# A new split of the rows over the cores, and another order of the first two chunks' K, in a transformer block on 8 cores

### What is the reference?

```python
xn = layernorm(x)
q, k, v = xn @ Wq + bq, xn @ Wk + bk, xn @ Wv + bv          # 16 heads of 128
w = softmax(q k^T / sqrt(128) + causal mask)
attn = (w v) @ Wo + bo
g = softmax(xn @ Wr^T), kept for the two best of 32, scaled to sum 1
ffn = sum over s, r of g[s] (xn @ U[s])[r] V[s, r] * (0.9 + 0.2 g . sigmoid(attr @ Wa))
out = x + attn + ffn
```

### What does the change do?

- Block 0 goes from the third core of a sequence to the first, block 46 from the third to the last, and block 56 from the last to the third: the first core owns 31 blocks, the third 10 (47 to 56), the last 8 (46 and 57 to 63). Chunks of a list that isn't a multiple of four are cut anew, so that none has one block.
- K of the first two chunks is ordered by column blocks: the first chunk's two first ones, the second chunk's two first ones, and then in turns. The 16 transposes of the second chunk come in one piece behind the first chunk's eighth group, with copies by ScalarE in place of VectorE.
- Wk and Wq come from DRAM in groups of 128 columns, laid out by group; the first four groups of Wk have a DMA and a semaphore each. The second chunk's rows are issued behind eight groups of Wk. The bias of V is loaded later.
- ScalarE runs one Ln ahead of the first row.
- The last block of the output is stored in four pieces.
- The place is two bits, tested one inside the other.

```diff
-OWN = [list(range(1, 31)), list(range(31, 46)), [0, *range(46, 56)], list(range(56, 64))]
+OWN = [list(range(31)), list(range(31, 46)), list(range(47, 57)), [46, *range(57, 64)]]
...
+PAIRS = [[0, 3], [1, 2]]
+KORDER = [(0, 0), (0, 1), (1, 0), (1, 1), (0, 2), (1, 2), (0, 3), (1, 3)]
...
+        def split(n):
+            return [4] * (n // 4 - (n % 4 == 1)), [[], [3, 2], [2], [3]][n % 4]
+        (kv, kvr), (q, qr) = split(b), split(self.n)
+        self.sub = kv[:6] + kvr + kv[6:] + q + qr
...
-        units = [("K", 0, *sets(1)), ("K", 1, 0, 0), ("V", 0, 0, 0), ("V", 1, *sets(2))]
+        units = [("V", 0, 0, 0), ("V", 1, *sets(2))]
...
+        for x in range(32):
+            c, cb = KORDER[x // 4]
+            self.groups.append(("K", c, cb * 4 + x % 4, range(16, 32) if x == 7 else range(0)))
...
-            for cb in range(NVC):
-                E.dma_start(out=bvb(cb), in_=bv_i[:, cb * 512:(cb + 1) * 512]).then_inc(s_bv, 16)
...
+            for x, (c, b) in enumerate(KORDER):
+                k_store(c, b)
+                if x == 3:
+                    for cb in range(NVC):
+                        E.dma_start(out=bvb(cb), in_=bv_i[:, cb * 512:(cb + 1) * 512]
+                                    ).then_inc(s_bv, 16)
+            own_store(0)
...
-                E.wait_ge(s_e2, 2 * NVC * (i + 1))
-                E.dma_start(out=out[i * 128:(i + 1) * 128, :], in_=xout(i)
-                            ).then_inc(s_out[i % NXR], 16)
+                nw = NVC if i == P.n - 1 else 1
+                w = D // nw
+                for x in range(nw):
+                    E.wait_ge(s_e2, 2 * (NVC * i + NVC // nw * (x + 1)))
+                    E.dma_start(out=out[i * 128:(i + 1) * 128, x * w:(x + 1) * w],
+                                in_=xout(i)[:, x * w:(x + 1) * w]).then_inc(s_out[i % NXR], 16)
...
+        def g_load(E, i, m, src, s):
+            E.dma_start(out=mem[:, R0 + i * D: R0 + (i + m) * D].rearrange("p (g n) -> p g n", n=D),
+                        in_=src[i: i + m].rearrange("g p n -> p g n")).then_inc(s, 16)
...
         def gpsimd_start(E):
             for t in range(4):
                 E.dma_start(out=xrow(t), in_=xb[t * 128:(t + 1) * 128, :]).then_inc(s_x[t], 16)
-            w_load(E, R0, 0, wk, s_w[0])
-            E.wait_ge(s_x[3], 16)
-            w_load(E, R0, 1, wk, s_w[1])
+            for i in range(4):
+                g_load(E, i, 1, wk, s_wk[i])
+            g_load(E, 4, 4, wk, s_w[1])
+            for t in range(4, 8):
+                E.wait_ge(s_tr, 4 * (t - 3))
+                E.dma_start(out=xrow(t), in_=xb[t * 128:(t + 1) * 128, :]).then_inc(s_x[t - 4], 16)
...
-            E.wait_ge(s_w[0], 16)
-            for t in range(4, 8):
-                x_load(t)
             E.wait_ge(s_w[1], 16)
-            w_load(E, R0, 2, wk, s_w[2])
+            g_load(E, 8, 4, wk, s_w[2])
             E.wait_ge(s_x[3], 32)
-            w_load(E, R0, 3, wk, s_w[3])
+            g_load(E, 12, 4, wk, s_w[3])
...
-                    if i % 4 == 0:
-                        E.wait_ge(s_w[i // 4], 16 if kind == "K" else 32)
+                    if kind == "K" and i < 4:
+                        E.wait_ge(s_wk[i], 16)
+                    elif i % 4 == 0:
+                        E.wait_ge(s_w[i // 4], 32 if kind == "Q" and i else 16)
                     for dc in range(DC):
                         mm = E.matmul(pf[n % 4][:, 0: sub * 128],
-                                      wblk(R0, i // 4)[:, dc * 512 + (i % 4) * 128:
-                                                       dc * 512 + (i % 4 + 1) * 128],
+                                      wgrp(i)[:, dc * 128:(dc + 1) * 128],
                                       xnt(b)[:, dc * CH: dc * CH + sub * 128],
...
+            E.wait_ge(s_ones, 1)
+            E.activation(out=lnv[1][:, :], in_=vst(0)[:, 128:129], func=AF.Ln, bias=LN_EPS
+                         ).then_inc(s_tbl, 1)
+            E.wait_ge(s_tbl, 1)
...
+                if n == 6:
+                    ln_rstd(E, 4)
+                if n == 7:
+                    for t in range(4, 8):
+                        if t < 7:
+                            ln_rstd(E, t + 1)
+                        tr_copies(E, t)
...
-        def core_place(E):
+        def by_place(E, program):
             E.wait_ge(s_pl, 16)
-            return E.to_reg(E.value_load(pls[0:1, 0:1]))
+            pair = E.to_reg(E.value_load(pls[0:1, 0:1]))
+            side = E.to_reg(E.value_load(pls[0:1, 1:2]))
+            for x in range(2):
+                with E.If_eq(pair, x):
+                    for y in range(2):
+                        with E.If_eq(side, y):
+                            program(E, PLANS[PAIRS[x][y]])
```

More of the change, by code:

```diff
@@ L61, in __init__ @@
         self.nt = b + self.n
-        self.sub = [min(4, b - 4 * c) for c in range(self.nkv)] + \
-                   [min(4, self.n - 4 * q) for q in range(self.nq)]
+        def split(n):
+            return [4] * (n // 4 - (n % 4 == 1)), [[], [3, 2], [2], [3]][n % 4]
+        (kv, kvr), (q, qr) = split(b), split(self.n)
+        self.sub = kv[:6] + kvr + kv[6:] + q + qr
         self.t0 = [sum(self.sub[:c]) for c in range(self.nc)]
@@ L87, in __init__ @@
             self.grp0[kind, c] = len(self.groups)
-            late = 4 if (kind, c) == ("K", 0) else 0
             for i in range(ng):
-                lo, hi = (min(m, max(0, x - late) * m // (ng - 2 - late)) for x in (i, i + 1))
+                lo, hi = (min(m, x * m // (ng - 2)) for x in (i, i + 1))
                 self.groups.append((kind, c, i, range(first + lo, first + hi)))
@@ L169, in __init__ @@
         for i, k in enumerate(blk):
-            part = self.own[k // 4]
-            if part and i % 4 and part[-1][1] + part[-1][3] == k % 4:
+            c = self.chunk[k]
+            part, l = self.own[c], k - self.t0[c]
+            if part and i % 4 and part[-1][1] + part[-1][3] == l:
                 G, lb, slot, m = part[-1]
@@ L174, in __init__, with kgrp, kblk @@
             else:
-                part.append((i // 4, k % 4, i % 4, 1))
+                part.append((i // 4, l, i % 4, 1))
+    def kgrp(self, c, i):
+        return KORDER.index((c, i // 4)) * 4 + i % 4 if c < 2 else self.grp0["K", c] + i
+    def kblk(self, c, cb):
+        return KORDER.index((c, cb)) if c < 2 else c * 4 + cb
     def nown(self, c):
@@ L204, in build_nc @@
     xq = nc.dram_tensor("xq", [NOMAX * 128, D], F32, kind="ExternalInput").ap()
-    wq = nc.dram_tensor("wq", [D, D], F32, kind="ExternalInput").ap()
-    wk = nc.dram_tensor("wk", [D, D], F32, kind="ExternalInput").ap()
+    wq = nc.dram_tensor("wq_g", [DC, 128, D], F32, kind="ExternalInput").ap()
+    wk = nc.dram_tensor("wk_g", [DC, 128, D], F32, kind="ExternalInput").ap()
     wv = nc.dram_tensor("wv", [D, D], F32, kind="ExternalInput").ap()
@@ L220, in build_nc @@
     of_i = nc.dram_tensor("ones_f", [1, 128], F32, kind="ExternalInput").ap()
-    pl_i = nc.dram_tensor("place", [1, 1], I32, kind="ExternalInput").ap()
+    pl_i = nc.dram_tensor("place", [1, 2], I32, kind="ExternalInput").ap()
     em_i = nc.dram_tensor("e_mat", [S, 128 * JC], BF16, kind="ExternalInput").ap()
@@ L259, in build_nc @@
         bks = e(nc.sbuf_tensor("bks", [128, DC], F32))
-        pls = e(nc.sbuf_tensor("pls", [1, 1], I32))
+        pls = e(nc.sbuf_tensor("pls", [1, 2], I32))
         onf = e(nc.sbuf_tensor("onf", [1, 128], F32))
@@ L294, in wblk, with wgrp @@
             return mem[:, r + cb * DC * 512: r + (cb + 1) * DC * 512]
+        def wgrp(i):
+            return mem[:, R0 + i * D: R0 + (i + 1) * D]
         def xnt(b):
@@ L395, in build_nc @@
         LAG = 3
-        LATE = {4: lambda P: 0, 8: lambda P: P.grp0["V", 0] + 8}
         NRT = 18
@@ L407, in build_nc @@
             sem(n) for n in ("ident", "consts", "masks", "wrs", "bo", "u", "vf"))
+        s_wk = [sem(f"wk{i}") for i in range(4)]
         s_w = [sem(f"w{i}") for i in range(NVC)]
@@ L428, in build_nc @@
         s_tx = [sem(f"xt_dma{i}") for i in range(2)]
+        s_tbl = sem("table")
         s_mm, s_aev, s_dev, s_ones = sem("mm"), sem("act_ev"), sem("dve_ev"), sem("v_ones")
@@ L478, in own_store, with k_store @@
                     ).then_inc(s_ost[c % 2], 16)
-            def k_store(c):
+            def k_store(c, b):
                 w = P.sub[c] * 128
[L482 to L489, removed]
+                kb = P.kblk(c, b)
+                E.wait_ge(s_aev, P.na[P.kgrp(c, 4 * b + 3) + 1])
+                E.dma_start(
+                    out=kt_scr.rearrange("(k p) r -> p k r", p=128
+                                         )[:, 4 * b: 4 * b + 4, P.t0[c] * 128: P.t0[c] * 128 + w],
+                    in_=kst(kb % 2).rearrange("p (k r) -> p k r", r=CH)[:, :, 0:w],
+                ).then_inc(s_kst[kb % 2], 16)
             def v_store(c):
@@ L496, in v_store @@
                     E.dma_start(
-                        out=v_scr[4 * b: 4 * b + 4, :, c * 516: c * 516 + w
```

(72 more changed lines are left out.)

### What does the profiler show before the change?

One profiled execution on the slowest core, in us unless ns is written; L12 is line 12 of the kernel. 1 busy time (PEld: TensorE's weight loads), 2 busy tenths in 40 slices (PEclk: granted clock), 3 DMA queues, 4 the chain that ended last, 5 costly groups with the idle time before them and its releaser, 6 DMA issues.

```text
span 3001.6 us, 51446 instructions; the slowest of 8 cores (2932.7 to 3001.6 us)
## 1 busy us (share of the span) xinstructions
PE 2945.1 (98%) x21412; PEld 1725.5 (57%) x21412; DVE 539.1 (18%) x1024; ACT 1109.7 (37%) x1116; POOL 59.9 (2%) x95
## 2 busy tenths in 40 slices
PE   4999999999999999999999999999999999999999
PEld 2444444444444444444444444478888888888844
DVE  2113213212212212212213023000000000000023
ACT  2200110010010011011011101179999999999900
POOL 1100000000000000000000000000000000000000
PEclk9999999999999999999999999999999999999999
DMA  9946433433433343433235843963213223222232
GB/s 160 165 82 113 78 74 74 84 73 69 84 78 73 75 84 71 72 83 78 71 78 130 172 78 78 258 161 129 72 71 132 71 79 124 71 93 108 76 135 112
DMA packets 297330, 297.98 MB, mean 99 GB/s; under 512 B 175827, under 2 KB 277236, under 8 KB 289780
## 3 DMA queue, kind: packets, MB, share of 16 engines
q1 hardware_dynamic: 115908, 185.22, 18.8%
q0 software_dynamic: 48048, 75.63, 17.0%
q10 hardware_dynamic: 133120, 33.56, 6.2%
HBM read 242.86 MB, written 89.39 MB: 111 GB/s over the span
## 4 chain that ended last, share of the span: by engine, by line
PE 70%; ACT 25%; issue 4%; DMA 1%; ACTq 0%; DVE 0%; POOL 0%; SPq 0%; DVEq 0%; POOLq 0%
PE ps L764 33%; PE ps L756 29%; ACT mem L1218 24%; PE ps L879 4%; PE ps L827 1%; PE ps L850 1%; PE ps L875 1%; DMA mem<-xo_scr 1%; PE ps L809 0%; DMA mem<-xb 0%; ACTq L1217 0%; PE ps L714 0%; ACT mem L1121 0%; PE ps L735 0%; DVE bns L891 0%
## 5 line engine op out<-in xcount | busy, mean ns | idle before, releaser
L764 PE MATMUL ps<-mem 128*128 128x512 bf16 x4608 | 1004.2, 381 | 8.2 <-ACT mem L1160 7.0
L756 PE MATMUL ps<-mem 128*128 128x512 bf16 x4096 | 886.7, 380 | 0.0
L1218 ACT ACTIVATE mem<-ps 128x1536 bf16<-128x1536 f32 (+1 forms) x656 | 870.4, 1488 | 15.4 <-PE ps L827 14.5
L764 PEld LDWEIGHTS ps<-mem 128*128 128x128 bf16 x4608 | 451.2, 98 | 553.5 <-issue 15.4
L756 PEld LDWEIGHTS ps<-mem 128*128 128x128 bf16 x4096 | 400.4, 98 | 483.0
L850 PE MATMUL ps<-mem 128*128 128x129 bf16 x7744 | 552.1, 221 | 0.4 <-ACT mem L1218 0.4
L827 PE MATMUL ps<-mem 128*128 128x256 bf16 (+2 forms) x3920 | 529.5, 271 | 8.6 <-ACT mem L1218 7.2
L850 PEld LDWEIGHTS ps<-mem 128*128 128x128 bf16 x7744 | 497.4, 98 | 15.4 <-issue 0.7
L1160 ACT ACTIVATE mem<-ps,bks 128x512 bf16<-128x512 f32 x256 | 175.6, 687 | 805.9 <-PE ps L764 802.5
L827 PEld LDWEIGHTS ps<-mem 128*128 128x128 bf16 x3920 | 308.1, 97 | 83.9 <-issue 14.3
L955 DVE TENSOR_TENSOR mem<-ps,mem 128x512 bf16<-128x512 f32 x256 | 177.3, 693 | 829.0 <-PE ps L756 829.0
(11 more groups left out here) (63 smaller groups left out, 254.1 us busy)
## 6 DMA issues: line engine op xcount, KB each, us to landing
v_scr<-mem SPq DMA_DIRECT2D x64, 516.0 KB, 5.1
mem<-v_scr SPq DMA_DIRECT2D x16, 2064.0 KB, 13.2
mem<-xb POOLq DMA_DIRECT2D x64, 512.0 KB, 6.1
kt_scr<-mem SPq DMA_DIRECT2D x64, 512.0 KB, 4.8
mem<-kt_scr SPq DMA_DIRECT2D x16, 2048.0 KB, 8.2
mem<-wk POOLq DMA_DIRECT2D x4, 2048.0 KB, 30.7
mem<-wv POOLq DMA_DIRECT2D x4, 2048.0 KB, 34.4
mem<-wq POOLq DMA_DIRECT2D x4, 2048.0 KB, 16.6
```

The lines of the kernel that those rows point to most:

```text
L756: mm = E.matmul(pf[n % 4], xnt(b)[:, dc * CH + rs * 128: dc * CH + (rs + 1) * 128], wblk(R1, vc)[:, dc * 512:(dc + 1) * 512], start=(dc == ...
L764: mm = E.matmul(pf[n % 4][:, 0: sub * 128], wblk(R0, i // 4)[:, dc * 512 + (i % 4) * 128: dc * 512 + (i % 4 + 1) * 128], xnt(b)[:, dc * CH ...
L1218: E.activation(out=ptp(n)[:, 0:w], in_=scp(n)[:, 0:w], func=AF.Exp, bias=-C_SHIFT, scale=SCALE).then_inc(s_ex, 1)
```

### How fast was the old version?

| what | value |
|---|---|
| runs of the kernel before | 3003.86, 3067.32, 3586.18 us |
| the profiled execution | 3003.2 us, span of its slowest core 3001.6 us |
| spans of cores 0 to 3 | 2932.7, 2943.9, 2939.2, 3001.6 us |
| spans of cores 4 to 7 | 2935.2, 2945.0, 2939.0, 3000.7 us |
| TensorE busy, core 3 | 2945.1 us (98% of the span) |
| ScalarE busy, core 3 | 1109.7 us (37%) |
| TensorE busy in 0:20, 20:40, 40:60, 60:80, 80:100 us, core 3 | 0, 8.54, 16.66, 15.11, 20.00 us |

### What did the forecast say?

The slowest core, core 3, was taken to bound the time: -18 us of attention left it last at 2983 us; 10 net at the start and 3 at the end gave 2970 us, 8 in 10 between 2947 and 3000.

### Faster or slower?

The kernel now needs 0.86% less time.

The changed kernel takes 2979.14 us (median of 5 runs; 2976.83 to 3029.93); the kernel before took 3004.98 us beside it. The ratio, without the runs in which the cores of a die show a lower granted clock, is 0.9914, with a 95% interval of 0.9897 to 0.9931: 0.9% faster. The profiled execution took 2977.5 us.

The account below looks back on a forecast made before the run.

Parts of the forecast that it names:

- the start: Core 3's start: late first transpose and eviction read as jumps over three other plans; now one jump, 10 us net gain.
- the end: Core 3's output end: storing the last rows in four parts gains 3 us.
- the split: Core 3's attention: block 46 for block 56, 474 pairs per head for 484, at 1.80 us a pair, -18 us.
- The price of a block of V: V projection: a block of V taken as 256 matmuls, 13.9 us at 216 ns.
- The second chunk's transposes in one piece: Start: the second chunk's 16 transposes come in a lump, about 12 us as the first did, against the gain.
- Core 0: Core 0 takes block 0: one pair plus Q, U stage and output (34.6 us), +36 us, to about 2969 us.
- Core 2: Core 2: one more block of K and V (+27.8), 9 more pairs (+16.2), one own block less (-34.6), about +9 us.

### Why was the prediction nearly right?

Forecast were 2970 us, 2947 to 3000; measured 2979. The sum was -18 us for attention on core 3, -10 for the start and -3 for the end, to 2983 - 13 = 2970 us.

- **The main cause, the split, was right.** Core 3, the last to end, gives block 56 for block 46 and has 474 pairs of blocks per head for 484; its attention took 861.3 us for 882.9. With the old lists of blocks put back alone, attention took 883.0 us and core 3's span went from 2975.5 to 2996.5 us; with the new lists alone in the kernel before, attention took 862.3 us and the time was 2986.1 us, 18.9 of the 25.8 us gained. The forecast priced a pair at 1.80 us, 18 us in all; ScalarE's busy time in attention fell by 18.3. What it missed, 3.4 us, is ScalarE's idle time. It came and went with the lists; that it fell because the short last tile of a head grew from 4 to 6 pairs is a reading that wasn't tested. (The price of a block of V, 13.9 us, is that of 64 matmuls at 216 ns; the 256 named beside it are a chunk's.)
- **The start was right in size, and half right in its reason.** The forecast read a late first transpose (28.97 us) and a late eviction as the passing over three other plans' code, and 10 us net were forecast; 10.6 were measured. Both waits did come back with the flat test of four plans alone put back. But the passing over was not the only bound: with the nested test alone put into the kernel before, the first transpose came 12.7 us earlier and the first V matmul only 1.2 us earlier, since TensorE then waited 15.5 us for Wk. With all of the change but the nested test, the first V matmul came at 176.5 us, 8.2 us later than before. Only both together gave 157.7. Which of the group-wise layout, the separate semaphores and the order of K shortened the wait for Wk wasn't tried.
- **The second chunk's transposes in one piece were priced well**: 12 us forecast, 12.4 measured (58.83 to 71.22 us).
- **The term that failed was the end**: "3 from storing the last rows in four parts". From the last output matmul to the end, the span grew from 6.8 to 8.1 us. Two effects are in it. With the nested test alone put into the kernel before, core 3's end went from 6.8 to 9.8 us; with the flat test alone put back into the changed kernel, it was 4.6 us for 8.1. So the new test, which makes core 3's plan the second in the code where it was the last, costs 3.0 to 3.5 us here, and the rest of the change, of which the four stores bear on the end, gives back 1.7 to 2.2. The forecast had counted the jumps into a plan and not the ones out of it. That the cost is in leaving past the other plans' code is supported by two things: before the change the same stretch was 17.2, 13.8, 11.2 and 6.8 us on cores 0 to 3, in the order of the code, and core 3 loads 4 packets of instructions in it with the nested test, 0 or 1 with the flat one.
- **Not forecast: the U stage, +4.8 us.** TensorE's wait for the second group's rows grew from 1.36 to 2.97 us, and the 16 matmuls behind it ran at a lower clock, 6.39 us for 3.63. On core 3 the wait was 1.4 to 2.0 us in the three kernels with the old loads of Wk and order of K, and 3.0 to 3.6 in the three with the new ones. Other cores don't follow that: core 7, which does core 3's work on the second sequence, waited 3.6 us with only the test nested, and core 2 waited 5.9 us, for 1.5, with only the new lists. Why those rows land later stays open.
- **Core 0 came out right by luck.** Forecast were 2969 us with nothing gained at its start; measured 2969.1 in the profiled run and 2959.4 to 2964.8 in three others. Its block cost 36.3 us outside attention (15.2 up to the U stage, 3.9 in it, 17.2 in the output; 34.6 forecast), its attention +27.4 and not +1.8 though the pairs rose by one only, and its start and end gave back 22.0 and 5.3. In attention TensorE was busy 10.8 us longer and idle 16.6 us longer; it waited 32.0 us for VectorE's normalising and masks, 14.1 before. With the new lists alone core 0's attention took 16.7 us more than before (24.3 us of such waits), with all the rest of the change alone 4.4 more (16.5 us). That its 31 blocks are 11 groups in a head for 10 is a likely reason, and wasn't tested.
- **Core 2 was priced by its blocks alone.** Forecast were about +9 us; measured +5.7. With the new lists alone in the kernel before it took 44.4 us more and ended level with core 3 (2983.6 us each): its 57 blocks then leave a chunk of one block, and its time from the first V to the first U matmul was 25.7 us longer than in the changed kernel, 16.1 of it a wait for transposed rows. So the chunks cut anew, which the forecast gave no price, are the likely reason that core 2 ended 30.6 us ahead of core 3 in the changed kernel; no run has them alone.

The sum of the misses is +4.8 (U) + 4.3 (the end) - 3.6 (attention) - 0.6 (start): 4.9 us on core 3's span, 2970 to about 2975; the other microseconds are a run's time over the span of its slowest core (2977.5 for 2975.5) and the spread of the runs.

### What carries over to other kernels?

When cores differ in work, price a moved block by the stage it is moved in and the core it is moved to: the last core gains only until the next one is last, and here core 0 ended only 6.4 us ahead of it afterwards. Look also at what a list's new length leaves over: a last chunk of one block went with 25.7 us more on core 2. Where two waits lie side by side, taking one away shows nothing (1.2 us here) until the other goes too (10.6 us). Here a core paid for the other plans' code on the way in and, as far as these runs show, on the way out.

### What was not expected of the hardware?

Passing over three plans held TensorE's first transpose to 28.95 us and ScalarE's first eviction behind a 19.17 us wait, where the same core, passing over one plan, started at 16.2 us with no such wait of ScalarE; at the end, the plan's place in the code made 3.0 to 3.5 us of the span. A 2.97 us wait of TensorE was followed by a granted clock of 0.78 and 16 matmuls in 6.39 us, while in the changed kernel with the flat test a 3.42 us wait at the same place was followed by 16 matmuls in the full-rate 3.63 us: the length of the wait alone didn't decide it.
